# A Mamba block and a SwiGLU on one core: Softplus in one activation, C kept in SBUF, more weighing on GpSimd, new orders

## The diff under test

Softplus is one ScalarE activation in place of Abs, Exp, Ln, Relu and four sums on TensorE. The feed-forward gate is one Silu with a scale in place of Tanh, a copy and two products; the branch `res` is copied, and turned by Silu later, both halves in one. B and C of a batch are picked by plain f32 products and both copied to SBUF, two buffers each, so the bank of C becomes a fourth decay bank and decays run three groups ahead. Norms read PSUM, and VectorE makes their small steps. GpSimd weighs the first `share[quad]` groups of each quad, eleven in a steady batch in place of five. Filler leaves the steady order of TensorE but for two. Each kind of batch has an order of its own.

```diff
-    DECAYS = 3
-    DENSE = 6 - DECAYS
+    DECAYS = 4
+    DENSE = 3
+    LEAD = 3
...
-        c_rep = sb("c_rep", [P, CHUNKS, T])
+        c_rep = pair("c_rep", [P, CHUNKS, T])
...
-        c_ps = pb("c_ps")
...
+        STEADY = dict(
+            plan=[["h", "S", "proj"],
+                  ["S", "xs0", "x1", "res1"],
+                  ["S", "gate0", "gate1", "gate2", "res0", "xs1", "up2", "up0"],
+                  ["S", "xd", "z0"],
+                  ["S", "z1", "c2", "b3", "b2", "up1", "down"],
+                  ["S", "c1", "c3", "b1"],
+                  ["S", "b0", "c0", "F2"],
+                  ["S", "F0"]],
...
+            act=[["hx"], [], ["h"], [], [], [], ["x1n"], [],
+                 ["x1", "xs0", "res1", "gate0", "gate1", "gate2"], [], [], [], ["res0", "xs1"], [], ["xd"], [],
+                 [], ["z0", "z1", "c2"], ["b3"], [], ["res", "b2"], [], [], ["c1"],
+                 ["c3"], [], [], ["b1", "b0"], [], ["y"], [], ["c0"]],
+            dve=[["W7"], [], [], ["combine1", "W0"], ["stats1"], ["mv1", "ve1"], ["nmr1"], ["W1"],
+                 [], [], [], ["W2"], [], [], ["up2"], ["up0", "W3"],
+                 [], [], [], [], ["combine0", "W4"], ["up1"], [], ["W5", "stats2"],
+                 ["mv2", "ve2"], [], [], [], ["nmr2", "W6"], [], [], []],
+            pool=["C0", "M1", "M2", "P1", "C1", "M3", "C2", "M4", "C3", "M5", "C4", "scale0", "M6", "C5", "M7", "C6", "P2", "scale1", "M0", "C7"],
+            share=[1, 1, 1, 2, 1, 2, 1, 2])
...
+            def silu_gate(it, b):
+                it.wait_full(act, f"gate{b}")
+                it.take(A(g_act[:, b, :], it.ps(f"gate{b}")[:, :], ACT.Silu, scale=WSCALE), f"gate{b}")
...
+                A(sres[it.next][:, :, :], sres[it.next][:, :, :], ACT.Silu)
...
+                it.wait_full(act, f"z{h}")
+                it.take(A(delta[:, h, :], it.ps(f"z{h}")[:, :], ACT.Softplus, bias=dtb[:, h:h + 1]), f"z{h}")
...
+            def take_c(it, name, side, q):
+                it.wait_full(act, name)
+                it.take(A(c_rep[side][:, q, :], it.ps(name)[:, :], ACT.Copy), name)
...
                 for n in range(GROUPS):
...
+                    if n + LEAD < GROUPS:
+                        exp_decay(it, n + LEAD)
+                    elif it.ins:
+                        exp_decay(Iteration(it.k0 + 1), n + LEAD - GROUPS)
+                    for name in it.order["act"][n]:
+                        step_of(it, name)
...
             def weigh_first(it, quad):
...
+                m = it.share[quad]
+                it.wait(pool, scanned, GROUPS, 0, BLOCKS * quad + m)
+                if quad < CHUNKS:
+                    it.wait_spread(pool, f"c{quad}")
+                c = c_rep[it.now][:, quad % CHUNKS, :].unsqueeze(1).broadcast_to([P, m, T])
+                TT(state[quad % 2][:, 0:m, :], state[quad % 2][:, 0:m, :], c, ALU.mult).then_inc(share_ready, 1)
...
-            def weigh(it, quad, batch=0):
-                it.wait(dve, scanned, GROUPS, batch, BLOCKS * (quad + 1))
-                it.wait(dve, c_ready, QUADS, batch, quad + 1)
...
-                mine = slice(1 if quad in SHARED else 0, BLOCKS)
+            def weigh(it, quad):
+                mine = slice(it.share[quad], BLOCKS)
+                it.wait(dve, scanned, GROUPS, 0, BLOCKS * (quad + 1))
+                if quad < CHUNKS:
+                    it.wait_spread(dve, f"c{quad}")
                 TT(state[quad % 2][:, mine, :], state[quad % 2][:, mine, :],
-                   c_ps[:, :].unsqueeze(1).broadcast_to([P, BLOCKS - mine.start, T]), ALU.mult
+                   c_rep[it.now][:, quad % CHUNKS, :].unsqueeze(1).broadcast_to([P, BLOCKS - mine.start, T]), ALU.mult
                    ).then_inc(weighted_ready, 1)
```

More of the change, by code:

```diff
@@ L16 @@
-import concourse.bass as bass
 from concourse import mybir
@@ L269, in mamba_swiglu_postln @@
[L269 to L274, removed]
@@ L287, in shares @@
[L287 to L297, removed]
@@ new lines, in mamba_swiglu_postln @@
+        FIRST = dict(
+            plan=[["S", "^res1", "^b1", "^c0", "^b2", "^c1", "^b3", "^c3"],
+                  ["S", "^c2", "gate0", "h", "xs0"],
+                  ["S", "res1", "gate1", "gate2", "res0"],
+                  ["S", "xs1", "xd", "z0", "z1"],
+                  ["S", "b3", "b2", "c2"],
+                  ["S", "c1", "c3", "b1", "b0"],
+                  ["S", "c0"],
+                  ["S"]],
+            bank={"^res1": 2, "^b1": 0, "^c0": 1, "^b2": 0, "^c1": 1, "^b3": 2, "^c3": 1, "^c2": 2, "gate0": 0, "h": 2,
+                  "xs0": 2, "res1": 1, "gate1": 2, "gate2": 0, "res0": 0, "xs1": 1, "xd": 1, "z0": 0, "z1": 2, "b3": 0,
+                  "b2": 2, "c2": 1, "c1": 0, "c3": 0, "b1": 2, "b0": 0, "c0": 0},
+            act=[["^b1"], ["^c0", "^b2"], ["^res1"], ["^c1"], ["^b3"], ["^c2"], [], ["h", "^c3"],
+                 ["gate0", "xs0", "res1", "gate1", "gate2"], [], [], [], ["res0", "xs1"], [], [], ["xd"],
+                 [], ["z0", "z1"], ["b3"], ["res"], ["c2", "b2"], [], ["c1"], [],
+                 ["c3"], ["b1"], [], ["b0", "c0"], [], [], [], []],
+            dve=[[], [], [], ["W0"], [], [], [], ["W1"],
+                 [], [], [], ["W2"], [], [], [], [],
+                 ["W3"], [], [], ["W4"], ["combine0"], [], [], [],
+                 [], [], [], ["W5", "W6"], [], [], [], []],
+            pool=["C0", "M1", "M2", "C1", "C2", "M3", "M4", "C3", "M5", "scale0", "scale1", "M6", "C4", "C5", "M7", "C6", "M0", "C7"],
+            share=[1, 1, 0, 2, 0, 2, 1, 2])
@@ L405, in iteration @@
             def iteration(it):
[L406 to L414, removed]
-                if it.done:
[L416 to L420, removed]
+                if it.done:
+                    row = (it.k0 - 2) * T
+                    Iteration(it.k0 - 1).wait_taken(sp, "down")
+                    sp.dma_start(y_rows[row:row + T, :].rearrange("(i t) m -> t i m", t=P), y_out[it.now][:, :, :]
                                  ).then_inc(y_free[it.now], 16)
@@ L463, in _ @@
             for _ in range(STIR_HEAD["h"]):
-                mm(c_ps[:, 0:P], ident[:, :], ident[:, :], start=True, stop=True)
+                mm(decay_ps[3][:, 0:P], ident[:, :], ident[:, :], start=True, stop=True)
             for h in range(HALVES):
@@ L617, in tail @@
                 for c in range(BLOCKS):
-                    if c == 0 and QUADS - 1 in SHARED:
-                        pe.wait_ge(share_ready, B * len(SHARED))
+                    if c < LAST["share"][QUADS - 1]:
+                        pe.wait_ge(share_ready, shared_by(B - 1, QUADS - 1))
                     else:
@@ L691, in iteration @@
                         if name == "du0":
-                            for _ in range(STIR_HEAD[name]):
-                                mm(decay_ps[0][:, 0:2 * P], ident[:, :], x_all[:, 0:2, :], start=True, stop=True)
                             pe.wait_ge(spread_made, 1)
-                            pe.wait_ge(delta_ready, 1)
+                            it.wait_taken(pe, "z0")
                             spread_delta(0)
@@ L701, in iteration @@
                             spread_delta(2)
-                    spread_c(Iteration(0), 0)
+                            spread_delta(3)
                     return
-                if it.k0 == 0:
-                    spread_delta(3)
-                for quad, names in enumerate(PLAN):
+                jobs = list(it.before)
+                for quad, names in enumerate(it.order["plan"]):
                     for name in names:
-                        if name == "C":
-                            if it.scan and not (it.k0 == 0 and quad == 0):
-                                spread_c(it, quad)
-                        elif name == "S":
+                        if name == "S":
                             if quad > 0 and it.scan:
@@ L749, in exp_decay, with normalise @@
                   ACT.Exp, scale=a_neg[:, col:col + 1]).then_inc(decay_ready, 1)
-            def normalise(it, batch, dst, src, rs, nmr, shift_ready):
-                it.wait(act, shift_ready, 1, batch, 1)
+            def normalise(it, name, dst, rs, nmr, shift_ready):
+                it.wait(act, shift_ready, 1, -1, 1)
                 for i in range(TILES):
-                    last = A(dst[:, i, :], src[:, i, :], ACT.Identity, scale=rs[:, i:i + 1], bias=nmr[:, i:i + 1])
-                return last
+                    last = A(dst[:, i, :], it.ps(name)[:, i * P:(i + 1) * P], ACT.Identity, scale=rs[:, i:i + 1],
+                             bias=nmr[:, i:i + 1])
+                it.take(last, name)
@@ new lines, in silu_u, with hold_res @@
+            def silu_u(it, h):
+                it.wait(act, g_ready, HALVES, -1, HALVES)
+                it.wait_full(act, f"xs{h}")
+                it.take(A(u[it.next][:, h, :], it.ps(f"xs{h}")[:, :], ACT.Silu, bias=cb[:, h:h + 1]), f"xs{h}")
+            def hold_res(it, name, side, h):
+                it.wait(act, g_ready, HALVES, -1, HALVES)
```

(201 more changed lines are left out.)

495 lines of the change are left out of this document (144 added, 351 removed).

## The program it belongs to

```python
h = x * rsqrt(mean(x * x) + 1e-5) * norm_w
xs, res = split(h @ in_proj_w.T, 2)                 # 256 channels each
u = silu(conv4(xs) + conv_b)
delta, Bm, Cm = split(u @ x_proj_w.T, [64, 80])     # rank 64, 16 states
delta = softplus(delta @ dt_proj_w.T + dt_proj_b)
deltaA = exp(einsum('bld,dn->bldn', delta, -exp(A_log)))
deltaB_u = (delta * u)[..., None] * Bm[:, :, None, :]
state = dA * state + dBu                            # a scan over the 512 steps
y = einsum('bdn,bn->bd', state, c)                  # at each step
y = (y + u * D) * silu(res)
x1 = layernorm(x + (y @ out_proj_w.T + x))
out = layernorm(x1 + (silu(x1 @ wg.T) * (x1 @ wu.T)) @ wd.T)   # weights int / 127
```

## Where the time went without the edit

| what | value |
|---|---|
| profiled execution | 541.12 us |
| its span | 539.4 us |
| PE (TensorE) busy | 486.3 us (90%) |
| DVE (VectorE) busy | 492.7 us (91%) |
| ACT (ScalarE) busy | 392.6 us (73%) |
| POOL (GpSimd) busy | 423.2 us (78%) |
| chain that ended last | PE 43%, DVE 22%, ACT 21%, issue 12% |
| scans L1218 | 298.4 us of VectorE |
| weighing L1228 | 122.7 us of VectorE |
| products L1037 | 286.4 us of GpSimd |

### One profiled run, no edit

One profiled execution on the slowest core, in us unless ns is written; L12 is line 12 of the kernel. 1 busy time (PEld: TensorE's weight loads), 2 busy tenths in 40 slices (PEclk: granted clock), 3 DMA queues, 4 the chain that ended last, 5 costly groups with the idle time before them and its releaser, 6 DMA issues.

```text
span 539.4 us, 6186 instructions
## 1 busy us (share of the span) xinstructions
PE 486.3 (90%) x2003; PEld 246.1 (46%) x2003; DVE 492.7 (91%) x552; ACT 392.6 (73%) x639; POOL 423.2 (78%) x219
## 2 busy tenths in 40 slices
PE   7977987999999999999999999999999996757885
PEld 6432442634454536434455436434554434423463
DVE  6877699989999899999999999999999999999953
ACT  3576896699767985799677985799587985655331
POOL 8759697988869888898779887898779886987510
PEclk9998998999999999999999999999999999759898
DMA  8060507600652025500661035500660035400000
GB/s 241 1 154 14 145 2 159 154 0 1 140 136 58 0 38 138 158 0 1 156 149 30 0 63 129 142 0 1 157 164 12 0 84 137 112 1 0 0 21 19
DMA packets 27392, 39.32 MB, mean 73 GB/s; under 512 B 3832, under 2 KB 10072, under 8 KB 27360
## 3 DMA queue, kind: packets, MB, share of 16 engines
q1 hardware_dynamic: 25168, 38.38, 29.7%
q10 hardware_dynamic: 2192, 0.55, 0.5%
HBM read 3.27 MB, written 2.10 MB: 10 GB/s over the span
## 4 chain that ended last, share of the span: by engine, by line
PE 43%; DVE 22%; ACT 21%; issue 12%; DMA 1%; POOLq 0%; POOL 0%; ACTq 0%; DVEq 0%; SPq 0%
DVE state L1218 15%; PE dense_ps L543 11%; ACT decay_ps L748 6%; PE y_ps L517 5%; PE dense_ps L594 5%; DVE state L1228 3%; PE dense_ps L545 3%; PE y_ps L515 3%; ACT L748 2%; PE c_ps L501 2%; PE dense_ps L568 2%; PE dense_ps L577 2%; ACT x L754 2%; ACT L844 2%; PE dense_ps L525 2%
## 5 line engine op out<-in xcount | busy, mean ns | idle before, releaser
L1037 POOL TENSOR_TENSOR prod<-du_rep,b_rep 128x2048 f32<-128x2048 f32 x63 | 286.4, 4546 | 58.3 <-DVE state L1218 32.6
L1218 DVE TENSOR_TENSOR_SCAN state<-decay_ps,prod 128x512 f32<-128x512 f32 x256 | 298.4, 1206 | 17.8 <-ACT decay_ps L748 17.5
L748 ACT ACTIVATE decay_ps<-delta_rep,a_neg 128x512 f32<-128x512 f32 x252 | 168.8, 690 | 37.9 <-DVE state L1218 37.6
L1228 DVE TENSOR_TENSOR state<-state,c_ps 128x1536 f32<-128x1536 f32 (+1 forms) x63 | 122.7, 1948 | 5.8 <-ACT c_rep L791 3.7
L525 PE MATMUL dense_ps<-x_all,ident 128*128 128x256 f32 x316 | 79.8, 394 | 2.6 <-ACT x_t L841 1.3
L525 PEld LDWEIGHTS dense_ps<-x_all,ident 128*128 128x128 f32 x316 | 59.1, 195 | 31.0 <-issue 13.5
L517 PE MATMUL y_ps<-state,gather 128*32 128x512 f32 x504 | 71.3, 640 | 0.0
L543 PE MATMUL dense_ps<-h_t,tap_t 128*128 128x512 f32 x128 | 60.5, 616 | 3.9 <-ACT h_t L806 3.9
L1062 POOL TENSOR_TENSOR state<-state,c_rep 128x512 f32<-128x512 f32 x40 | 51.3, 1281 | 0.0
L501 PE MATMUL c_ps<-bc,pick 64*128 64x512 f32 x64 | 32.2, 503 | 12.3 <-DVE state L1228 12.3
L543 PEld LDWEIGHTS dense_ps<-h_t,tap_t 128*128 128x128 f32 x128 | 23.8, 194 | 39.4 <-issue 39.4
(11 more groups left out here) (205 smaller groups left out, 712.7 us busy)
## 6 DMA issues: line engine op xcount, KB each, us to landing
du_rep<-z_wm SPq DMA_DIRECT2D x64, 256.0 KB, 5.0
delta_rep<-z_ln SPq DMA_DIRECT2D x64, 256.0 KB, 4.5
out_dram<-y_out SPq DMA_DIRECT2D x7, 256.0 KB, 2.3
state<-L_attn_in_proj_w_in ACTq DMA_DIRECT2D x1, 256.0 KB, 3.1
x_all<-L_attn_x_in SPq DMA_DIRECT2D x1, 256.0 KB, 3.5
state<-L_ffn_w_gate_in SPq DMA_DIRECT2D x1, 192.0 KB, 9.5
state<-L_ffn_w_up_in SPq DMA_DIRECT2D x1, 192.0 KB, 4.8
state<-L_ffn_w_down_in SPq DMA_DIRECT2D x1, 192.0 KB, 4.7
```

The source lines that it names most:

```text
L748: A(decay_ps[n % DECAYS][:, :], decay_ps[n % DECAYS][:, :] if spread_first else delta_rep[:, h, c, :], ACT.Exp, scale=a_neg[:, col:col + 1 ...
L1037: TT(prod[quad % 2][:, :, :], du_rep[:, h, :, :], b, ALU.mult).then_inc(prod_ready, 1)
L1218: dve.tensor_tensor_scan(state[n // BLOCKS % 2][:, n % BLOCKS, :], decay_ps[n % DECAYS][:, :], prod[n // BLOCKS % 2][:, n % BLOCKS, :], 0. ...
L1228: TT(state[quad % 2][:, mine, :], state[quad % 2][:, mine, :], c_ps[:, :].unsqueeze(1).broadcast_to([P, BLOCKS - mine.start, T]), ALU.mult ...
```

## Timing with the edit

Slower: a run takes 12.6% more time than it did.

The changed kernel takes 609.16 us (median of four, 608.06 to 612.69), the kernel before 541.3 us: a ratio of 1.126 with a 95% interval of 1.121 to 1.132. It is slower by 68 us, and inside the predicted range.

A forecast was written before the change was run, and what follows sets the result against it. VectorE, kept waiting by GpSimd, was to bound the steady batches: 67.5 us in turn or 54 + 16 = 70, against 60.0. Over eight batches 60 to 80 us more, less perhaps 3 at the start, gave 598 us, range 560 to 630.

The forecast's parts named there:

- The step from setup to the weighing: Setup's 512-wide product of two SBUF operands took 1.80 us, kept waiting for GpSimd; so weighings and GpSimd products probably exclude each other.
- 54 us of VectorE's work: Steady batch: 58.05 us busy, less 3.2 for six blocks and 1.3 for gate products, plus 0.6 for norm steps.
- eight waits of 2 us: Steady batch: each of VectorE's eight weighings finds GpSimd busy for some 2 us more, 16 us in all.
- `ve` and `nmr` of both norms: Steady batch: the small steps of the norms, new on VectorE, were to add 0.6 us.
- The bound by turns: Steady batch: GpSimd's 55 us and VectorE's 12.4 us of weighing, in turn, need 67.5 us against 60.0.
- The gains: The shorter start gives back perhaps 3 us; VectorE's work per batch falls from 58.05 to about 54 us.
- the case that the two engines run side by side: Rival: weighings and GpSimd's products overlap, VectorE some 56 us per batch, about 510 us; chance of faster 0.15.

## Afterwards

### Why the prediction was right

**The main cause.** VectorE, the engine that sets the pace of the changed kernel (busy 68.8 of 69.0 us in a steady batch), stands still inside its own instructions. After the change C lies in SBUF, so the weighing of the states takes both operands from there, and two small norm steps per norm were given to VectorE as well; GpSimd is busy 63 of those 69 us, nearly all of it in products and weighings that read SBUF. Whichever of the two comes second waits until the other is done. With all banks, orders and VectorE's work as in the changed kernel, and GpSimd filling its buffers with a constant in place of multiplying, the time was 525.4 us against 609.2; VectorE's busy time fell by 100 us (555.2 to 454.8). Nearly all of that is in the waiting instructions: 38 weighings of 1536 columns at 2447 ns in place of 1749 (27 us), 23 of 1024 columns at 1711 in place of 1211 (12 us), 14 steps `nmr` (minus the mean times the power, four columns) at 2447 in place of 228 (31 us), 14 steps `ve` (variance plus epsilon, four columns) at 2416 in place of 538 (26 us): about 96 us. The 26 us of `ve` stand apart: it waited for the fills too, which are shorter than the products, so they go with the length of GpSimd's instruction and not with its reading. Without them most of the 84 us would still be gained, some 58 by subtraction. That time shows the cause; such a kernel leaves the products and weighings of GpSimd out and is none to use.

**The step from setup to the weighing held.** The prediction took from one setup instruction, which ended just after GpSimd's, that two operands in SBUF make VectorE wait. In the kernel before, with nothing altered but that six weighings of eight read C from SBUF, the time rose from 541.7 to 575.0 us, the five of them of 1536 columns went from 1754 to 2169 ns, GpSimd's products from 4546 to 5081, and the two weighings left on PSUM stayed at 2287. The sixth, of 2048 columns, came first, and GpSimd waited for it instead. The page "SBUF — State Buffer" of the Trainium skill, section "Who interferes with whom", states it as a rule: a VectorE instruction with two SBUF inputs contends with a GpSimd instruction that reads SBUF, and not with one that only writes. The traces agree on both halves: 2447 ns beside reads, 1749 ns beside fills.

**The size was right for a reason that was partly wrong.** The prediction put a batch at 54 us of VectorE's work and eight waits of 2 us, 70 us, and the kernel at 598; a batch took 68.5 and the kernel 609.2. But the weighings waited 0.7 us (five per batch) and 0.5 us (three), 5 us in all and not 16. The rest is a term that was mis-sized: `ve` and `nmr` of both norms were put at 0.6 us per batch and took 9.7 (two of 2.42 and two of 2.45, on average). What is left of VectorE's 68.3 us per batch is the 54 us of work that the prediction had. Two errors cancelled, and that the sum came out near is luck. Nor are the small steps alone the cause: with them back on GpSimd and C still in SBUF the kernel took 615.9 us; the weighings waited 45 us more, and VectorE's idle time before scans grew by 33 us. With C in PSUM, the same move gained 40 us (625.6 to 585.4).

**The bound by turns did not set the time.** The prediction also reckoned that GpSimd's work and VectorE's weighing, which it took to exclude each other, need 67.5 us per batch in sequence. That it lies 1 us below the batch measured proves nothing: with six blocks per batch moved back to VectorE the sum is 4.5 us smaller, yet the time rose to 648.5 us. What sets the time of these two kernels is VectorE: its own work, and for each instruction on SBUF operands the rest of whatever GpSimd is in the middle of.

**The gains were there.** The first scan starts at 28.60 us in place of 31.66. VectorE has less to do: in the run with fills it was busy 454.8 us, against 492.7 in the kernel before. That run's 525 us is the nearest measure of the kernel without the turns, and is not quite the 510 us that the prediction gave for the case that the two engines run side by side; VectorE's longest waits in it were for TensorE's sums, 15 us. What a kernel that does all of the work would gain with C in PSUM is open: the attempt made here gave up one of four decay banks and took 585.4 us. New waits for decays and for the bank of C are the likely reason; they were read from the trace of its twin with the small steps on VectorE.

TensorE's clock is not the main cause. It fell to 0.838 of full speed on average, a mixture of 2.4 and 1.2 GHz: in the trace after it was full until 293 us and half from 294 to 307 us, where TensorE stood idle from 292.7 to 297.9 us and from 300.0 to 304.2 us. The second of these pauses lasted until the norm that needs `nmr` was done, so VectorE's waiting has a part in TensorE's pauses. And the run with fills had 0.888 and was faster than the kernel before with 0.966.

### What to carry to other kernels

Before an operand of a VectorE instruction is moved from PSUM to SBUF, look at what GpSimd is doing then: if GpSimd reads SBUF all the time, keep one of the two operands in PSUM, or the instruction may wait for the rest of GpSimd's. Do not look for this in idle time or in the lists of waits: compare the mean duration of one form of instruction in two places, and see whether it ends with a neighbour's. In a balance of work between two such engines, reckon with the rest of the longest instruction of the other, above all for tiny steps, and with where in the order each instruction falls.

### What the runs showed of the hardware that was not expected

- A step on four elements per partition costs VectorE up to 4.45 us if it begins just after a GpSimd product of 4.5 us has begun; with GpSimd idle it takes 0.17 us. That holds for `ve`, with one tensor and a constant as operands, as for `nmr`, with two tensors (up to 4.26 us).
- The two kinds differ beside GpSimd's fills, which only write: the weighings no longer waited (1749 ns), nor did `nmr` (0.13 to 0.16 us, but 0.70 twice beside a GpSimd product that reads), while `ve` still took 538 ns on average, up to 771.
- GpSimd waits as well: a product of 4.5 us that began behind a weighing grew by about what that had left (begun at 280.02 us, with 1.66 us of a weighing to come, it took 6.05), and one that began without it did not; the profile counts that as busy, so GpSimd showed 84% busy in the slower kernel, against 78% before.
